# A four-layer graph network on one core: in-degrees from window keys, scatter addresses inside the build, zero stores moved to other stages, and the gather stage's sums one group later

**Profile.** One profiled execution on the slowest core, in us unless ns is written; L12 is line 12 of the kernel. 1 busy time (PEld: TensorE's weight loads), 2 busy tenths in 40 slices (PEclk: granted clock), 3 DMA queues, 4 the chain that ended last, 5 costly groups with the idle time before them and its releaser, 6 DMA issues.

```text
span 3766.3 us, 58802 instructions
## 1 busy us (share of the span) xinstructions
PE 3263.1 (87%) x22119; PEld 2843.1 (75%) x22119; DVE 2164.9 (57%) x4433; ACT 1954.5 (52%) x3073; POOL 1892.0 (50%) x1727
## 2 busy tenths in 40 slices
PE   3789888888689969997999999945788999898998
PEld 1677677777579959996999799935677777777776
DVE  8788677777588858887222422243344444444436
ACT  4688787887444445547665555543333333333321
POOL 4000000000056647877777467747777777777730
PEclk9999999999789989998999799976899999999999
DMA  3789888889367774442544154323467777676764
GB/s 131 216 227 247 230 229 232 228 230 256 88 206 239 233 257 155 129 133 52 168 134 132 35 166 130 108 87 95 158 235 252 258 246 253 232 264 220 276 229 174
DMA packets 299731, 712.90 MB, mean 189 GB/s; under 512 B 65271, under 2 KB 167446, under 8 KB 284215
## 3 DMA queue, kind: packets, MB, share of 16 engines
q1 hardware_dynamic: 167180, 436.77, 36.9%
q10 hardware_dynamic: 52298, 174.64, 13.2%
q0 software_dynamic: 79968, 97.68, 12.0%
HBM read 503.59 MB, written 254.50 MB: 201 GB/s over the span
## 4 chain that ended last, share of the span: by engine, by line
PE 35%; POOL 22%; issue 9%; DVE 4%; ACT 3%; DMA 1%; ACTq 0%; POOLq 0%; DVEq 0%
PE PS L740 28%; POOL PAN L431 22%; PE PS L1733 2%; PE PS L718 1%; DVE PAN L549 1%; PE PS L1367 1%; ACT ST L1475 1%; ACT CX L537 1%; PE PS L704 1%; DVE CX L546 0%; PE PS L1375 0%; ACTq L809 0%; PE PS L1386 0%; DVE XL L1078 0%; PE PS L1773 0%
## 5 line engine op out<-in xcount | busy, mean ns | idle before, releaser
L980 POOL DMA_INDIRECT shares<-dst_f,spare x832 | 1007.9, 1211 | 579.9 <-PE PS L740 240.2
L431 POOL DMA_INDIRECT PAN<-table,src_i x832 | 814.7, 979 | 308.0 <-issue 278.8
L740 PE MATMUL PS<-CX,XH 125*128 125x376 f32 x2000 | 466.8, 315 | 56.9 <-DVE XL L1078 26.2
L1819 ACT ACTIVATE BB<-PAN,ew 128x128 f32<-128x128 f32 x832 | 254.1, 388 | 460.6 <-DMA PAN<-table,src_i 460.6
L740 PE MATMUL PS<-CX,XL 125*128 125x376 f32 x2000 | 460.6, 312 | 0.0
L537 ACT ACTIVATE CX<-PAN 125x3125 fp32r<-125x3125 uint8 x106 | 298.2, 2815 | 273.9 <-PE PS L740 246.2
L884 ACT ACTIVATE DEG<-PS 125x1250 uint8<-125x1250 bf16 x250 | 303.0, 1212 | 112.4 <-PE PS L671 63.0
L740 PEld LDWEIGHTS PS<-CX,XH 125*128 125x128 f32 x2000 | 314.1, 195 | 60.5 <-DVE XL L1078 32.2
L625 PE MATMUL PS<-hot 128*128 128x250 bf16 x1250 | 258.3, 290 | 103.2 <-ACT CA L859 47.1
L549 DVE TENSOR_REDUCE PAN<-PAN 125x5 f32<-125x1875 uint8 x200 | 345.9, 1771 | 0.0
L740 PEld LDWEIGHTS PS<-CX,XL 125*128 125x128 f32 x2000 | 313.7, 194 | 0.0
(11 more groups left out here) (334 smaller groups left out, 6687.8 us busy)
## 6 DMA issues: line engine op xcount, KB each, us to landing
PAN<-counts SPq DMA_DIRECT2D x300, 390.6 KB, 3.6
shares<-SSB ACTq DMA_DIRECT2D x70, 1600.0 KB, 6.9
XP<-shares SPq DMA_DIRECT2D x50, 1600.0 KB
PAN<-shares SPq DMA_DIRECT2D x50, 1600.0 KB
BB<-start_penalty SPq DMA_DIRECT2D x104, 512.0 KB
shares<-blank ACTq DMA_DIRECT2D x15, 3200.0 KB, 13.8
turned<-DEG SPq DMA_DIRECT2D x50, 781.2 KB, 9.7
PAN<-turned SPq DMA_DIRECT2D x100, 390.6 KB, 3.3
```

Of the source, the lines that this page charges most:

```text
L431: nc.gpsimd.indirect_dma_start(out=gbuf[g % 2][:, k, :], out_offset=None, in_=source, in_offset=bass.IndirectOffsetOnAxis(ap=src_i[:, t:t ...
L740: last = nc.tensor.matmul(wide_ps[b][h][:, 0:w], halves[part][0:TN, s * SUBJ + j, :], cast_part(v, j, h), start=(s == 0 and j == 0 and par ...
L980: nc.gpsimd.indirect_dma_start(out=shares_flat, out_offset=bass.IndirectOffsetOnAxis(ap=share_at[:, t:t + 1], axis=0), in_=share[:, t:t + ...
L1819: last = nc.scalar.activation(weighed[:, k, :], gbuf[g % 2][:, k, :], ACT.Copy, scale=ew[:, g * GT + k:g * GT + k + 1])
```

**Old kernel.**

- time, median of 3 runs: 3758.61 us (3756.3 to 3760.2)
- profiled execution: time, span: 3767.99 us, 3766.3 us
- TensorE, VectorE, ScalarE, GpSimd busy: 87%, 57%, 52%, 50% of the span
- chain that ended last: PE 35%, POOL 22%, issue 9%, DVE 4%, ACT 3%
- granted TensorE clock, mean: 0.938

**Reference program.**

```python
edge_index = jnp.stack([src, dst])
x = _layernorm(x + gin(x, edge_index))         # 3 x: z = h + segment_sum(h[src], dst); two linears, batch norms
x = _layernorm(x + mean_by_src(x, edge_index)) # segment_sum(x[col], row) / max(deg(row), 1); two linears
x = _layernorm(x + sage(x, edge_index))        # segment_sum(x[src], dst) / max(deg(dst), 1); batch norm, relu, + x
# last block
w = edge_weight / max(segment_sum(edge_weight, dst), EPS)[dst]
neigh = segment_max(relu(x @ W_pool + b)[src] * w, dst)          # weighted maximum over the edges
h = relu(normalize(x @ W1_self + neigh @ W1_neigh + b1))
out = relu(h @ W2_self + segment_sum(h[src] * w, dst) / max(deg, 1) @ W2_neigh + b2)
```

**Change tried.** In-degrees are no longer summed by the ScalarE evictions of the turned blocks; VectorE counts them from the window keys, five counts for each of the 10 blocks. They are stored in runs of five and loaded back as 125 x 50 in the fourth dense stage. The addresses of the scatters are computed in two halves inside the build (slices 6 and 8) and not at its end, and the first 60 of 832 scatters are issued in the last two slices of the build. The 15 zero stores that remain after the build go out as 6 right behind it and 9 after the first dense stage (before: one in each of 10 chunks of the first dense stage, 5 after it). In the gather stage the sums and the placing of group g follow in the turn of group g + 1, and node steps come one group later.

```diff
-PART_AT = {DONE_AT[c] + 2 + d: c * NBLK + d for c in range(NBLK - 1) for d in range(NBLK)}
+STEP_AT = tuple(at + 1 for at in DONE_AT[:-1])
+PART_AT = {STEP_AT[c] + 2 + d: c * NBLK + d for c in range(NBLK - 1) for d in range(NBLK)}
-ZEROS_AT = {"dense1": (1,) * 10, "taken1": 5, "dense2": (0,) * 10}
+ZFIRST = 6
+ZEROS_AT = {"built": 6, "taken1": 9}
+SHARES_AT = (60, 168, 168, 218, 218)
+SHARES_FROM = 2 * NBLK - 2
...
# act_dense, n == 1 and c == 0
-                    store_degrees(act, 0, rin, rin_ready, rin_out)
+                    act.wait_ge(rin_ready, 1)
+                    act.dma_start(degree_rows[0:1, :].rearrange("o (q p c) -> p (o q) c", p=NWIN, c=WIN),
+                                  rin[0:NWIN, :].rearrange("p (q c) -> p q c", c=WIN)).then_inc(rin_out, 16)
...
# act_build, take_turn
-                                     turn_ps[turn_item(k, r) % 2][0:TN, :, :, 0:TN], ACT.Copy,
-                                     accum_out=in_sums[:, m, at:at + 1]).then_inc(turn_taken, 1)
+                                     turn_ps[turn_item(k, r) % 2][0:TN, :, :, 0:TN], ACT.Copy
+                                     ).then_inc(turn_taken, 1)
...
# act_build_rest
             act.wait_ge(blank_out, 16)
+            blank_slices(act, ZEROS_AT["built"])
...
# pool_build, in each slice k
+                if k >= SHARES_FROM:
+                    each = SHARES_AT[0] // (2 * NBLK - SHARES_FROM)
+                    for n in range((k - SHARES_FROM) * each, (k - SHARES_FROM + 1) * each):
+                        pool_share(pool, n)
...
+        def window_degrees(dve, first, count, local, c):
+            for x in range(count):
+                placed_after(dve, nc.vector.scalar_tensor_tensor(
+                    out=degree_junk, in0=local[:, x, :], scalar=iota[:, c:c + 1], in1=bc(ones[:, 0:1], 128),
+                    op0=ALU.is_equal, op1=ALU.mult, accum_out=degree_win[:, first + x, c:c + 1]))
# dve_window_keys: parts 6, 8, 9, 10, 11 each add
+                window_degrees(dve, first, count, local, 0)      # 0 to 4
...
# dve_build
+                                if shares_made == HL:
+                                    placed_after(dve, column)
+                                    dve.sem_inc(share_ready, 1)
+                    if k in (6, 8) and i < 17:
+                        dve_share_places(dve, (k - 6) // 2, i)
             dve.wait_ge(pair_made, NBLK * PAIRS)
             placed_after(dve, column)
-            dve.wait_ge(spare_made, 1)
-            dve_share_places(dve)
             dve.sem_inc(share_ready, 1)
...
# dve_in_degrees
-            dve.wait_ge(turn_taken, TURNS * NBLK * TPB)
-            nc.vector.tensor_reduce(out=rin[0:TN, :], in_=in_sums.rearrange("p c j -> p j c"), axis=AX.X, op=ALU.add)
-            dve.drain()
-            nc.vector.tensor_scalar(rin[0:TN, :], rin[0:TN, :], 1.0, None, ALU.max)
-            dve.drain()
-            nc.vector.reciprocal(rin[0:TN, :], rin[0:TN, :]).then_inc(rin_ready, 1)
+            placed_after(dve, nc.vector.tensor_scalar(rin[0:NWIN, :], degree_win[0:NWIN, :, :].rearrange("p q c -> p (q c)"),
+                                                      1.0, None, ALU.max))
+            nc.vector.reciprocal(rin[0:NWIN, :], rin[0:NWIN, :]).then_inc(rin_ready, 1)
...
# act_in_mean
             spread_degrees(act, 0, A[:, 0:N], rin_out, rin_spread)
+            act.dma_start(rin[0:TN, :], degree_rows[0:1, :].rearrange("o (j p) -> p (o j)", p=TN),
+                          allow_slow_non_contiguous=True).then_inc(rin_out, 16)
...
# pe_last (act_last and dve_last follow: DONE_AT becomes STEP_AT in all node steps)
                 turn_ends(g)
                 if g + 1 < G:
                     turn_messages(g + 1)
+                if g:
+                    sum_ends(g - 1)
                 if g in PART_AT:
                     part(PART_AT[g], 1)
-                sum_ends(g)
+            sum_ends(G - 1)
...
# dve_last
                 scan_group(g)
                 if g in PART_AT:
                     take_part(PART_AT[g], 0)
+                if g:
+                    place(g - 1)
                 select_ends(g)
                 if g in PART_AT:
                     take_part(PART_AT[g], 1)
-                place(g)
+            place(G - 1)
```

More of the change, by code:

```diff
@@ L55 @@
 DONE_AT = tuple(11 + 21 * (c // 2) + 11 * (c % 2) for c in range(NBLK - 1)) + (G,)
-PART_AT = {DONE_AT[c] + 2 + d: c * NBLK + d for c in range(NBLK - 1) for d in range(NBLK)}
+STEP_AT = tuple(at + 1 for at in DONE_AT[:-1])
+PART_AT = {STEP_AT[c] + 2 + d: c * NBLK + d for c in range(NBLK - 1) for d in range(NBLK)}
 ZPARTS = 5
 ZBUILT = 7
-ZEROS_AT = {"dense1": (1,) * 10, "taken1": 5, "dense2": (0,) * 10}
+ZFIRST = 6
+ZEROS_AT = {"built": 6, "taken1": 9}
+ZEROS_TOLD = {1: 5, 2: 4}
+SHARES_AT = (60, 168, 168, 218, 218)
+SHARES_FROM = 2 * NBLK - 2
 NCAST = 3
@@ L151, in build_program @@
         base_i = sb("base_i", [1, G], I32)
-        zneed_i = sb("zneed_i", [1, G], I32)
         ident_h = sb("ident_h", [128, 128], BF16)
@@ L172, in build_program @@
         plan_more = row_stats[0:1, :, :, :].rearrange("p b t s -> p (b t s)")
-        plan_f = plan_more[:, 2 * NBLK:3 * NBLK]
+        plan_f = plan_more[:, 2 * NBLK:3 * NBLK + 1]
         row_mv = sb("row_mv", [128, 2, TPB, 2])
@@ L205, in build_program @@
         near_far = PAN[0:G, 2048:2048 + GE]
-        zneed_f = PAN[0:1, 1024:1024 + G]
         base_f = PAN[0:1, 1280:1280 + G]
-        beyond = PAN[0:1, 2048:2048 + NBLK * G].rearrange("p (g c) -> p g c", c=NBLK)
         most = B[:, 2560 + 4 * T + G:2560 + 4 * T + 2 * G]
@@ L213, in build_program @@
         row_pen = DEG[0:G, 4688:4688 + GE]
-        in_sums = DEG[0:TN, 5728:5728 + TURNS * NBLK * TPB].rearrange("p (c j) -> p c j", c=TURNS)
+        degree_win = DEG[:, 5728:5728 + NBLK * WIN].rearrange("p (q c) -> p q c", c=WIN)
+        degree_junk = DEG[:, 5792:5920]
         stage_of = DEG[:, 2176:5312]
@@ L235, in build_program @@
         lo_spare = spare[:, :]
-        share_lo, share_hi = src_f[:, 0:T], ew[:, 0:T]
+        place_tmp = [AA[:, 4160 + j * HL:4160 + (j + 1) * HL] for j in range(5)]
         left = [AA[:, b * 640:(b + 1) * 640].rearrange("p (j f) -> p j f", f=D) for b in range(2)]
@@ L312, in build_program @@
         blank_out = sem("blank_out")
+        blank_first = sem("blank_first")
         blank_built = sem("blank_built")
@@ L771, in build_program, with blank_told @@
         slices, known_blank = [ZBUILT * ZPARTS], [ZBUILT]
-        def blank_slices(act, n):
+        def blank_told(act):
             while known_blank[0] < slices[0] // ZPARTS:
@@ L778, in blank_slices @@
                 known_blank[0] += 1
+        def blank_slices(act, n):
             for _ in range(n):
@@ L806, in act_dense @@
                 if n == 1 and c == 0:
-                    store_degrees(act, 0, rin, rin_ready, rin_out)
+                    act.wait_ge(rin_ready, 1)
+                    act.dma_start(degree_rows[0:1, :].rearrange("o (q p c) -> p (o q) c", p=NWIN, c=WIN),
+                                  rin[0:NWIN, :].rearrange("p (q c) -> p q c", c=WIN)).then_inc(rin_out, 16)
                     act.wait_ge(xp_ready, 2 * NBLK)
                     act.dma_start(bias_raw, a["bias_rows"]).then_inc(bias_in, 16)
-                blank_slices(act, ZEROS_AT[f"dense{n}"][c])
+                if c == ZEROS_TOLD[n]:
+                    blank_told(act)
                 if n == 2 and c == 0:
@@ L830, in act_split_rows @@
             if m == 0:
-                act.wait_ge(blank_built, 16 * ZBUILT * 10)
+                act.wait_ge(blank_first, 16 * ZFIRST * 10)
+                act.wait_ge(blank_built, 16 * (ZBUILT - ZFIRST) * 10)
             act.wait_ge(bn_coef, 2 * m + 2)
@@ L848, in blank_part @@
                 act.dma_start(piece(shares, c)[:, r * 3200:(r + 1) * 3200].rearrange("p (m f) -> p m f", m=4),
-                              SSB[:, 0:800].unsqueeze(1).to_broadcast([128, 4, 800])).then_inc(blank_built, 16)
+                              SSB[:, 0:800].unsqueeze(1).to_broadcast([128, 4, 800])
+                              ).then_inc(blank_first if c < ZFIRST else blank_built, 16)
                 blanks[0] += 1
@@ L927, in sp_build, with pool_share @@
                              stage[at % 2].rearrange("p (s f) -> p s f", s=NBLK)).then_inc(turned_out[at % 2], 16)
+        def pool_share(pool, n):
+            half, i = divmod(n, HL)
+            r, q = divmod(i, 3)
+            t = half * HL + q * LANE + r
+            if n == 0:
+                pool.wait_ge(share_ready, 1)
+                pool.wait_ge(blank_first, 16 * ZFIRST * 10)
+            if n == HL:
+                pool.wait_ge(share_ready, 2)
+                for b in range(3):
+                    pool.wait_ge(shares_out[b], 16 * ((n - b + 2) // 3))
+                pool.wait_ge(blank_built, 16 * (ZBUILT - ZFIRST) * 10)
+                pool.wait_ge(shares_blank, NBLK - ZBUILT)
+            elif n > 2:
```

(124 more changed lines are left out.)

**Effect.** The kernel now needs 2.1% more time.

| | before | after |
|---|---|---|
| time, median of 8 | 3757.45 us | 3834.97 us (3828.47 to 3839.25) |
| ratio, 95% interval | | 1.0209 (1.0198 to 1.022) |
| profiled execution: time, span | 3767.99 us, 3766.3 us | 3836.44 us, 3834.6 us |
| busy PE, DVE, ACT, POOL | 87%, 57%, 52%, 50% | 85%, 57%, 50%, 49% |
| granted TensorE clock, mean | 0.938 | 0.929 |

A forecast was written before the change was run, and what follows sets the result against it. Bounds: TensorE, ScalarE and VectorE feeding each other in the build, TensorE in dense stages, GpSimd's issue of 832 gathers. Terms -11, -10, +2, +2 and +7 us sum to -10 us: 3748 us, range 3724 to 3765.

The forecast's parts named there:

- The zeros: Zero stores behind the build and ahead of the second batch norm: +2 us for issuing, +2 us for meeting the first panels.
- The scatters: The 60 early scatters in the build: no term in the sum, only a risk of holding back the last counts store.
- The strongest way to slower: Build: pairs wait for VectorE, 60 scatters hold back last counts store; 25 us lost, near 3783 us; slower had chance 0.15.
- The degree store: Start of first dense stage: storing in runs of five removes ScalarE's bias-load stall and TensorE's wait behind it, -11 us.
- ScalarE's accumulator reads: Build: 250 evictions each lose a 0.19 us read, 47.5 us of ScalarE's time; a fifth stays as gain, -10 us.
- The gather stage: Shift by one group gains nothing in the loop; behind the last gather 5.5 us plus about 1.5 us, +7 us.

**Why the prediction was wrong.**

It forecast 3748 us (a gain of 10 us) within 3724 to 3765 us, and the kernel took 3835 us. The main cause: the zero stores moved to places where transfers are in flight that the engines wait for. Right behind the build ScalarE waits for the last store of the count matrix; that store took 75.6 us to land beside 19.7 MB of zeros (14.8 us before the change), and ScalarE stood 59.1 us; the panel loads of the first dense stage waited for the same store. With the zero stores alone put back into the first dense stage the kernel took 3749.9 us, level with before (ratio 0.9995).

- **The zeros, priced at 4 us.** This is the step that failed. The sum took 2 us for issuing them, because five zero stores had cost 3.12 us of issue before, and 2 us for meeting the first panels, a figure that no row gave. It did not ask what share of the DMA engines a counts store and panels, in pieces of 1.25 and 3.1 KB, would get beside zeros in rows of 25.6 KB. Without the early scatters, with the zeros moved, the kernel took 3784.6 us (ratio 1.0088), so the zeros alone cost some 33 us; the slowest panel then took 57.0 us to land, and the first two dense stages took 12 and 13 us longer than with neither move.
- **The scatters, priced at nothing in the sum.** Alone they cost nothing that can be measured: with the zeros put back and the scatters kept, the ratio was 0.9995. But they waited for their own landings, and so the last counts store left GpSimd 40 us later than before, at 950.5 us, 1.6 us ahead of the zeros; 30 of the 40 us are the scatters, the rest was there one store earlier. With neither, or with either alone, the store lands in 13.3 to 15.6 us; with both, in 75.6 us, and the loss grows from 33 to about 78 us. A sum of separate terms cannot hold such a term.
- **The strongest way to slower, put at 3783 us.** It named the right store, held back by the 60 scatters, but set it beside VectorE's added work in the build as what would be lost. VectorE's work was the smaller matter: the build's last pair matmul ended 2 to 12 us later than before (908.9 us) in the six profiled executions of kernels with the counts and addresses. What made the late store dear was the zeros, which that sentence left out.
- **The degree store, priced at -11 us.** The mechanism was right, and the size too: with the store in runs of five the bias load behind it holds ScalarE 2.62 us and not 13.44 us, and TensorE waits 2.63 us there and not 11.29 us. The first dense stage, from its first to its last matmul with a panel, took 357.2 us before and 342.8 to 344.7 us in five traces with the new store (355.3 us in the sixth, where zeros held up its panels). In the medians no gain shows: with only the degrees and addresses changed the kernel took 0.9995 of the time before (0.9983 to 1.0007).
- **ScalarE's accumulator reads, priced at -10 us.** All 250 are gone, and the build ended no sooner but 2 to 12 us later. This term had the wrong sign. The waits of the pair matmuls changed hands. The view of waits in the build, 60 to 940 us, after the change (total, times, longest, in us):

```profile
PE PS L629 <- ACT CC L871: 39.5, 9, 5.6
PE PS L629 <- DVE hot L1212: 36.9, 52, 3.5
PE PS L629 <- ACT CA L871: 31.1, 58, 8.4
```

  For ScalarE they waited 70.6 us, 83.6 us before (the prediction counted 47.1 us, the larger of two rows); for VectorE, which got the counts and the addresses, 36.9 us, 19.4 us before. What one engine gained the other took: +17.5 against -13.0 us. The longer build is the likeliest place where the gain of the degree store went: with only the degrees and addresses changed it ended 8.2 us later, and the first dense stage was 12.5 us shorter. That rests on one trace of each kernel, and of the changes in the build none was tried alone.
- **The gather stage, priced at +7 us.** The tail was sized well: from the end of the last gather's issue to the end of the program it took 144.1 us before and 152.3 us after. But the loop, from the first gather to the last, shrank from 1092.3 to 1084.3 us, which the prediction had ruled out since GpSimd showed no wait there. This is the change's work and not chance: the loop took 1082.8 to 1086.1 us in all five traces with the shift, 1091.0 and 1092.3 us in the two without. The gaps of over 0.6 us between gathers, seven or eight in each trace, took 19.3 to 21.9 us with the shift and 26.0 and 27.8 us without, though the profile gives them to "issue". Why they shrank was not shown. With the gather stage put back the time did not change (0.9995 against 1.0004), so the net is zero.

**What to carry to other kernels.**

A bulk store that nobody waits for is not free: before it is moved, list the transfers that will be in flight with it and who waits for each, above all those in small pieces whose reader has nothing else to do. Put filler traffic under a stage that is bound by an engine and loads ahead, as the first dense stage was, and keep it away from the seams between stages. When two moves meet on one resource, test the four corners: here the times were 1.0004 of before with neither move, 0.9995 with the early scatters alone, 1.0088 with the moved zeros alone and 1.0209 with both, so 0.8% is the zeros' own and 1.3% lies in the meeting. And idle time that a profile calls "issue" may still shrink when other engines are relieved, as in the gather loop.

**What the runs showed of the hardware that was not expected.**

Two queues in flight together shared the DMA engines nearly piece for piece and not byte for byte. Beside zeros in 25.6 KB rows, 851 pieces (1.06 MB) of the queue with the counts store were moved in 60 us and 828 pieces (19.10 MB) of the queue with the zeros; beside zeros in 6.4 KB pieces it was 495 pieces (0.52 MB) and 521 (3.29 MB) in 13 us; for panels beside zeros in 25.6 KB rows 483 pieces (1.36 MB) and 516 (11.85 MB) in 38 us. So a store of 1.6 MB beside 19.7 MB of large pieces took 75.6 us, about as long as everything together (21.3 MB at the 306 GB/s of that stretch take some 69 us), and 13.3 to 15.6 us with no zeros beside it. And issuing is not free when pieces are many: six stores of 128 pieces held ScalarE 4.54 us, six of 512 pieces 41.03 us, and one tiny load behind 6,250 pieces of 4 bytes 13.44 us.
